# Channel attention on eight cores: another order of score products, values turned by picked columns, four batches of normalising

### What does this kernel compute?

```python
x = x + tanh(g_xattn[2]) * channel_attention(layernorm(x), ctx)
x = x + tanh(g_ffn[2]) * swiglu(layernorm(x))      # then causal attention and a ternary-weight MLP

def channel_attention(qkv, y):                     # 16 heads of 8 neighbouring tokens, 256 channels
    q = qkv.reshape(bs * 16, 8, 256)
    k = v = y.reshape(bs * 16, 8, 256)
    s = 1 / sqrt(sqrt(8))
    weight = softmax(einsum('bct,bcs->bts', q * s, k * s))   # 256 x 256 for each head
    return einsum('bts,bcs->bct', weight, v).reshape(bs, -1, 256)
```

### What does the change do?

The loop ends at the last maximum, and the last units are written out by hand. In a unit, both remaining score products for maxima come before the values; the fourth head's score product moves into the next unit, behind the rows of maxima. The copied values are turned by a product with 36 picked columns of the identity in place of a transpose of 128, and normalised in batches of units (0,1), (2,3), (4), (5,6,7). The values of the last two units have banks of the maxima. There are fewer fillers at the start and in the first units, none in steady units, and a few at the end. Most clips move behind the maxima, and four clips and two of the roundings move to SwiGLU, whose SiLU table is now loaded ahead by a small activation.

```diff
@@ -1098,6 +1098,8 @@
         self.norm = Norm(ph, g.stats, EPS)
         self.xn = ph.sb("xn", [P, NT, C])
         self.ps_x = [ph.ps(f"x{h}", [P, 2 * ROWS])[:, 0:ROWS] for h in range(CH)]
+        self.table = ph.sb("table", [P, 1])
+        self.late_clipped = ph.sem("late_clipped")
         self.late_rounded = ph.sem("late_rounded")
         self.xn_ready = ph.sem("xn_ready")
         self.xt_made = ph.sem("xt_made")
@@ -1112,15 +1114,26 @@
         for h in range(CH):
             dve.wait_ge(self.high_ready, h + 1)
             nc.vector.tensor_tensor(g.xl[:, h], self.ps_x[h], g.xh[:, h], ALU.subtract).then_inc(self.low_ready, 1)
+        for n in range(4):
+            w = weight_half(g.bit_raw, 4 + n // 2)
+            if n % 2 == 0:
+                nc.vector.tensor_scalar(w, w, g.gw_inv[:, 2:3], -1.0, ALU.mult, ALU.max).then_inc(self.late_clipped, 1)
+            else:
+                dve.wait_ge(self.late_clipped, n)
+                nc.vector.tensor_scalar(w, w, 1.0, MAGIC_ROUND, ALU.min, ALU.add).then_inc(self.late_clipped, 1)
 
     def scalar(self, act):
         nc, g = self.nc, self.g
-        for i in (4, 5):
+        for i in (2, 3):
             round_half(nc, g, i).then_inc(self.late_rounded, 1)
         for h in range(CH):
             act.wait_ge(self.xt_made, h + 1)
             nc.scalar.copy(g.xh[:, h], self.ps_x[h]).then_inc(self.high_ready, 1)
-        act.wait_ge(self.late_rounded, 2)
+        nc.scalar.activation(self.table[:], g.gates[:, 0:1], ACT.Silu)
+        for i in (4, 5):
+            act.wait_ge(self.late_clipped, 2 * (i - 3))
+            round_half(nc, g, i).then_inc(self.late_rounded, 1)
+        act.wait_ge(self.late_rounded, 4)
 
...
@@ -1371,6 +1384,8 @@
 MAXROW = 3 * HT
 VC = HT + 1
 NU = NT * NGRP
+SLOTS = 3
+BATCHES = ((0, 1), (2, 3), (4,), (5, 6, 7))
 
 
...
-    rec = ph.sb("rec", [P, 2, NBLK])
+    rec = ph.sb("rec", [P, 2, SLOTS * NBLK])
     table = ph.sb("table", [P, 1])
     at = ph.sb("at", [P, NT, 2, NGRP, NBLK, HT])
     ps_m = [ph.ps(f"m{i}", [P, 2, C]) for i in range(3)]
     ps_s = [ph.ps(f"s{i}", [P, 2, C]) for i in range(3)]
     ps_q = ph.ps("q", [P, 2, C])
     ps_o = ph.ps("o", [P, 2, C])
...
@@ -1441,6 +1457,13 @@
     def chunk(n):
         return slice(n * P, (n + 1) * P)
 
+    def summed(u):
+
+        return ps_o[:, u % 2] if u < NU - 2 else ps_m[NU - u][:, 0]
+
+    def batch_of(u):
+        return next(n for n, units in enumerate(BATCHES) if u in units)
+
     with nc.Block(no_gpsimd_drain=True) as block:
...
@@ -1489,7 +1512,7 @@
                 step(norm.apply(nc, q[:, r], g.x, r))
                 step(nc.vector.tensor_copy(qh[:, r], q[:, r]))
                 nc.vector.tensor_tensor(ql[:, r], q[:, r], qh[:, r], ALU.subtract).then_inc(q_ready, 1)
-            clips(0, 1, 2)
+            clips(0)
             dve.wait_ge(blanks_ready, 1)
             after = Steps(dve, at_steps)
 
@@ -1506,39 +1529,40 @@
                 wait(dve, s_made, entry(u - 2, NBLK - 1) + 1 if u > 1 else 0)
                 nc.vector.tensor_tensor(qs_max[:, u % 2], ps_q[:, 0], qs[:, r, grp], ALU.add).then_inc(qm_ready, 1)
 
-            def normalise(u):
-
-                r, grp = divmod(u, NGRP)
-                dve.wait_ge(ot_made, u + 1)
-                ot = ps_q[:, 1].rearrange("p (h m e) -> p h m e", h=2, m=NBLK)
-                after(nc.vector.reciprocal(rec[:], ot[:, :, :, HT]))
-                nc.vector.tensor_tensor(at[:, r, :, grp], ot[:, :, :, 0:HT],
-                                        rec[:].rearrange("p h (m o) -> p h m o", o=1)
-                                        .to_broadcast([P, 2, NBLK, HT]), ALU.mult).then_inc(at_ready, 1)
+            def normalise(n):
+
+                units = BATCHES[n]
+                r, grp = divmod(units[0], NGRP)
+                dve.wait_ge(ot_made, units[-1] + 1)
+                ot = ps_t[:, :, 0:len(units) * NBLK * VC].rearrange("p h (b e) -> p h b e", e=VC)
+                inv = rec[:, :, 0:len(units) * NBLK]
+                after(nc.vector.reciprocal(inv, ot[:, :, :, HT]))
+                nc.vector.tensor_tensor(at[:, r, :, grp:grp + len(units)].rearrange("p h g m e -> p h (g m) e"),
+                                        ot[:, :, :, 0:HT],
+                                        inv.rearrange("p h (b o) -> p h b o", o=1)
+                                        .to_broadcast([P, 2, len(units) * NBLK, HT]), ALU.mult).then_inc(at_ready, 1)
 
             def added(r):
                 dve.wait_ge(xt_made, r + 1)
                 add_tile(nc, dve, g, r, ps_m[r][:, 0], g.gates[:, 2:3], x_done, stats_done)
 
-            for k in range(NU + 4):
-                if k < NU:
-                    maximum(k, 0)
-                    maximum(k, 1)
-                if within(k - 1, NU):
+            for k in range(NU):
+                maximum(k, 0)
+                maximum(k, 1)
+                if k:
                     queries_with_max(k - 1)
-                if k < NU:
-                    maximum(k, 2)
-                if within(k - 4, NU):
-                    normalise(k - 4)
-                if k < NU:
-                    maximum(k, 3)
-                if k == NU:
-                    clips(3, 4, 5, 6)
-                if k == NU + 1:
-                    added(0)
-                    clips(7, 8)
-                if k == NU + 2:
-                    clips(9, 10, 11)
+                maximum(k, 2)
+                for n, units in enumerate(BATCHES):
+                    if units[-1] + 4 == k:
+                        normalise(n)
+                maximum(k, 3)
+            clips(1)
+            queries_with_max(NU - 1)
+            normalise(2)
+            clips(2)
+            added(0)
+            clips(3, 4, 5, 6, 7)
+            normalise(3)
             added(NT - 1)
             dve.wait_ge(stats_done, NT)
 
@@ -1563,11 +1587,11 @@
             def evacuate(u):
                 act.wait_ge(av_made, u + 1)
                 wait(act, ot_made, u - 1)
-                nc.scalar.copy(osb[:, u % 2], ps_o[:, u % 2]).then_inc(o_ready, 1)
-
-            def exponentials(u):
+                nc.scalar.copy(osb[:, u % 2], summed(u)).then_inc(o_ready, 1)
+
+            def exponentials(u, heads=range(NBLK)):
                 wait(act, av_made, u - 2)
-                for m in range(NBLK):
+                for m in heads:
                     e = entry(u, m)
                     act.wait_ge(s_made, e + 1)
                     nc.scalar.activation(prob[:, u % 3, m], ps_s[e % 3][:], ACT.Exp).then_inc(s_taken, 1)
@@ -1579,19 +1603,19 @@
                     round_half(nc, g, i).then_inc(rounded, 1)
 
             queries_taken(0)
-            for k in range(1, NU + 3):
+            for k in range(1, NU):
                 if within(k - 3, NU):
                     evacuate(k - 3)
-                if k - 1 < NU:
-                    exponentials(k - 1)
+                exponentials(k - 1)
                 if k == 1:
                     queries_taken(1)
-                if k == NU:
-                    round_weights(0)
-                if k == NU + 1:
-                    round_weights(1, 2)
-            round_weights(3)
-            act.wait_ge(rounded, 4)
+            exponentials(NU - 1, range(NBLK - 1))
+            evacuate(NU - 3)
+            exponentials(NU - 1, range(NBLK - 1, NBLK))
+            evacuate(NU - 2)
+            evacuate(NU - 1)
+            round_weights(0, 1)
+            act.wait_ge(rounded, 2)
 
         @block.tensor
         def _(pe):
@@ -1649,21 +1673,26 @@
                 for n in range(CH):
                     for m in range(NBLK):
                         b = r * BT + grp * NBLK * HT // TO + m * HT // TO
-                        ins = nc.tensor.matmul(ps_o[m * BLK:m * BLK + VC, u % 2], g.va[:, n, b, m % (TO // HT)],
+                        ins = nc.tensor.matmul(summed(u)[m * BLK:m * BLK + VC], g.va[:, n, b, m % (TO // HT)],
                                                prob[:, u % 3, m, n], start=(n == 0), stop=(n == CH - 1))
                 ins.then_inc(av_made, 1)
 
-            def transposed(u):
-
+            def turned(u):
+
+                n = batch_of(u)
+                slot = u - BATCHES[n][0]
                 pe.wait_ge(o_ready, u + 1)
-                wait(pe, at_ready, u)
-                for n in range(CH):
-                    ins = nc.tensor.transpose(ps_q[:, 1, chunk(n)], osb[:, u % 2, chunk(n)], g.ident[:])
+                if slot == 0:
+                    wait(pe, at_ready, n)
+                picked = g.ident[:].rearrange("p (m e) -> p m e", m=NBLK)[:, :, 0:VC]
+                for i in range(CH):
+                    dst = ps_t[:, i, slot * NBLK * VC:(slot + 1) * NBLK * VC].rearrange("p (m e) -> p m e", e=VC)
+                    ins = nc.tensor.matmul(dst, osb[:, u % 2, chunk(i)], picked, start=True, stop=True)
                 ins.then_inc(ot_made, 1)
 
             def result(r):
 
-                pe.wait_ge(at_ready, NGRP * (r + 1))
```

(67 more changed lines are left out.)

### Where does the old version spend its time?

One profiled execution on the slowest core, in us unless ns is written; L12 is line 12 of the kernel. 1 busy time (PEld: TensorE's weight loads), 2 busy tenths in 40 slices (PEclk: granted clock), 3 DMA queues, 4 the chain that ended last, 5 costly groups with the idle time before them and its releaser, 6 DMA issues. The chain is left out here.

```text
span 262.5 us, 6610 instructions; the slowest of 8 cores (260.1 to 262.5 us)
## 1 busy us (share of the span) xinstructions
PE 219.2 (83%) x2654; PEld 189.7 (72%) x2655; DVE 168.4 (64%) x397; ACT 133.7 (51%) x278; POOL 109.8 (42%) x115
## 2 busy tenths in 40 slices
PE   0058999899899979999998988877799789997962
PEld 0034589887789979999988865545599768886651
DVE  0699587555635677455547868869616555667893
ACT  1477470397144376466425066677645247832711
POOL 1386201396710199788701099500100178004640
PEclk9999999999999999999999999999999999999999
DMA  5999999996230035640003800000000140000001
GB/s 104 293 356 327 330 320 328 353 257 194 104 124 0 2 84 165 233 120 2 0 2 103 304 1 4 2 0 2 0 2 0 26 157 4 2 2 2 0 2 40
DMA packets 9293, 28.57 MB, mean 109 GB/s; under 512 B 1390, under 2 KB 2542, under 8 KB 8240
## 3 DMA queue, kind: packets, MB, share of 16 engines
q1 hardware_dynamic: 9024, 27.33, 32.5%
q0 software_dynamic: 240, 0.83, 1.1%
HBM read 27.90 MB, written 0.26 MB: 107 GB/s over the span
## 5 line engine op out<-in xcount | busy, mean ns | idle before, releaser
L1227 POOL TENSOR_TENSOR experts_low<-ahead_moe_raw,experts_high 128x768 fp32r<-128x768 f32 x18 | 34.9, 1949 | 21.3 <-ACT experts_high L1195 21.3
L163 PE MATMUL wkv_ps_free<-all_ones_bf 128*128 128x128 bf16 x304 | 21.1, 234 | 13.7 <-POOL wkv_shift L446 13.7
L163 PEld LDWEIGHTS wkv_ps_free<-all_ones_bf 128*128 128x128 bf16 x304 | 19.5, 105 | 16.6 <-issue 15.3
L1499 DVE TENSOR_REDUCE ca_neg_max<-ca_ps_m 128x2 fp32r<-128x512 f32 x32 | 20.5, 685 | 3.4 <-PE ca_ps_m L1619 3.4
L1573 ACT ACTIVATE ca_prob<-ca_ps_s 128x512 f32<-128x512 f32 x32 | 16.5, 603 | 9.0 <-PE ca_ps_s L1640 8.3
L1268 DVE TENSOR_TENSOR moe_hid_l<-moe_hid,moe_hid_h 128x512 fp32r<-128x512 f32 x13 | 13.8, 1062 | 8.9 <-ACT moe_hid_h L1218 8.9
L867 POOL TENSOR_TENSOR experts_low<-ahead_moe_raw,experts_high 128x768 fp32r<-128x768 f32 x8 | 16.3, 2060 | 1.2 <-DVE ret_yn L824 1.0
L1234 DVE TENSOR_TENSOR moe_silu<-moe_silu,moe_ps_u 128x512 f32<-128x512 f32 x13 | 8.9, 687 | 11.2 <-ACT moe_silu L1201 11.2
L1328 PE MATMUL moe_ps_y<-experts_high,moe_hid_h 128*128 128x256 f32 x52 | 14.8, 285 | 0.6 <-DVE moe_hid_l L1268 0.6
L1307 PE MATMUL moe_ps_g<-experts_xh,experts_high 128*128 128x256 f32 x52 | 14.2, 294 | 1.3 <-POOL experts_low L1227 1.3
L1195 ACT CAST experts_high<-ahead_moe_raw 128x768 fp32r<-128x768 f32 x18 | 14.9, 829 | 0.4 <-PE moe_ps_y L1328 0.4
(11 more groups left out here) (372 smaller groups left out, 667.8 us busy)
## 6 DMA issues: line engine op xcount, KB each, us to landing
ahead_moe_raw<-in_moe_w SPq DMA_DIRECT2D x13, 768.0 KB, 4.7
swi_w_swi_raw<-in_swi_w SPq DMA_DIRECT2D x1, 2304.0 KB, 9.5
wkv_xs<-in_x_all SPq DMA_DIRECT2D x4, 512.0 KB, 9.0
all_v<-in_ctx SPq DMA_DIRECT2D x2, 1024.0 KB, 13.6
all_vt<-in_ctx_t SPq DMA_DIRECT2D x1, 2048.0 KB, 24.6
all_bit_wq<-in_ca_k SPq DMA_DIRECT2D x1, 1024.0 KB, 18.1
ahead_ret_pack<-in_ret_pack SPq DMA_DIRECT2D x1, 1024.0 KB, 21.0
all_bit_raw<-in_bit_gate_w SPq DMA_DIRECT2D x1, 1024.0 KB, 23.6
```

What stands on the lines that cost most here:

```text
L163: nc.tensor.matmul(bank[:, 0:P], g.ones_bf[:], g.ones_bf[:], start=True, stop=True)
L1227: nc.gpsimd.tensor_tensor(g.low[:, t % ring], g.moe_raw[:, t % RAW], g.high[:, t % ring], ALU.subtract).then_inc(low_ready, 1)
L1499: nc.vector.tensor_reduce(neg_max[:, u % 2, :, m, MAXROW:MAXROW + 1], ps_m[(NBLK * u + m) % 3][:], AX.X, ALU.max, negate=True).then_inc(ma ...
```

### How long did it take before?

| | |
|---|---|
| median of 3 runs | 264.53 us (263.46 to 265.2) |
| the profiled execution | 264.37 us, span of its slowest core 262.5 us |
| spans of the other cores | 260.1 to 261.7 us, granted TensorE clock 0.984 to 1.000 |
| channel attention on core 0 | about 139.6 to 187.7 us, granted clock 1.00 |
| maxima, VectorE | 32 reductions, 20.5 us, idle before them 3.4 us |
| exponentials, ScalarE | 32, 16.5 us, idle before them 9.0 us |
| score products, TensorE | 64, 7.9 us, idle before them 5.4 us for an exponential |
| fillers in the stage, TensorE | 128 on the bank of the values, 84 on the banks of the maxima, 219 ns each, one every 59 ns or so |
| first SiLU table load of SwiGLU | starts at 194.67 us, 1.28 us |

### Faster or slower?

The kernel now needs 2.6% less time.

The changed kernel takes 257.01 us (median of 4 runs, 256.75 to 258.19) where the kernel before takes 264.0 us (263.09 to 265.2). The ratio is 0.9741 with a 95% interval of 0.9688 to 0.9794, so 5.4 to 8.2 us were gained. The profiled execution took 256.98 us.

A forecast was written before the change was run, and what follows sets the result against it. VectorE was taken to set channel attention's pace, held back by TensorE's order; start 1.5, first units 1.7, steady units 2.6, end 2.4 and SwiGLU zero sum to 8.2 us, 7.2 kept: 257.3 us, range 255.3 to 260.3.

The forecast's parts named there:

- Start: Channel attention up to the first maximum: 36 fillers, then four, and one clip let it begin near 144.2 us; gain 1.5 us.
- First units: First units of channel attention: shorter fillers and earlier maxima products cut VectorE's waits, one of 1.47 us; gain about 1.7 us.
- Five steady units: Steady loop units: moved fourth score product, fewer turned columns and normalisings bring 3.73 us to 3.2 each; gain 2.6 us.
- turning by 36 picked columns and normalising in batches: Steady units: most turned columns go and normalising, 0.45 us a unit, falls to every second; part of the 2.6 us.
- End: Last maximum to last statistics: own banks and one batch of three bring 13.1 us to 10.7; gain 2.4 us.
- SwiGLU: SwiGLU: added clips and roundings, 2.3 us of ScalarE before the first SiLU, against a 1.28 us table load gone; about zero.
- The rival: Channel attention: fewer fillers halve TensorE's clock for some 10 us, about 265 us; chances given: within 1% 0.05, slower 0.01.
- The allowance: Whole sum: 8.2 us cut to 7.2, since each wait uncovered may hand part to the next engine.

### Why was the prediction right, and where it was not?

The prediction was 257.3 us (255.3 to 260.3), and the kernel takes 257.01 us, a ratio of 0.9741 (0.9688 to 0.9794) to before. **The main cause is the order of TensorE's work in channel attention.** Both remaining score products for maxima stand ahead of the values, and the fourth head's score product stands in the next unit, where the exponential that frees its bank has long been done. With that order alone put back into the changed kernel, the stretch from first to last maximum takes 28.3 us in place of 25.35 on cores at full clock (29.6 before the change) and 33.3 to 34.7 us on three cores whose clock then fell, and the whole kernel, lengthened by that lower clock, takes 267.4 us. With the last units' turns and values put back into strict turn the stage takes 1.26 us more, so order, measured by one change at a time, is worth 4.2 of the 7.6 us that the stage gained. Fewer fillers are the second cause: those of the start and of the first units, put back into the changed kernel, cost 1.35 us before the first maximum and 1.29 us behind it.

- **Start, forecast 1.5 us: 1.34.** The forecast blamed fillers that outlast their wait, and three clips on VectorE. Each of the two alone holds the start back. With the long fillers put back into the changed kernel the first maximum comes after 6.11 us (4.76 in the changed one, 6.10 before); with the fillers cut in the kernel before, and its clips left, it comes after 5.77.
- **First units, forecast 1.7 us: 1.7. Five steady units, forecast 2.6 us: 2.6.** Up to the first maximum of the fourth unit 11.12 us became 9.46, and from there to the end of the last maximum 18.46 became 15.90. A steady unit went from 3.73 to 3.20 us, the 3.2 that was forecast. In the first units the fillers count most: the 24 in place of 12 in the second and third unit cost 1.3 us when put back, the order 0.45. In the steady units it is the order: 2.5 us when put back, as a wait of 0.56 to 0.63 us for an exponential then returns in them. The sum for the steady units is right in part by luck, since the next step was wrong in it.
- **Wrong: that turning by 36 picked columns and normalising in batches take work off the path.** The forecast counted the columns left out as TensorE's gain. The turn of a unit takes 0.63 us in place of 0.44, because the product runs as four instructions where two transposes did, and at the median none is shorter (279 ns against 277). The Trainium skill's page TensorE: Matmul & The Clock Gate (section Terms) speaks of a transpose mode on this chip that is "4× faster for FP32"; the trace agrees that the transpose is the cheaper of the two, though not with a factor of four. With whole transposes and unit-by-unit normalising put back into the changed kernel, a steady unit takes 3.09 us in place of 3.20, its stage takes 40.2 us in place of 41.0, and the one execution of that kernel took 255.86 us. This step was wrong in sign by 0.8 us, half of it behind the loop. What the batches alone do was not tried: in the changed kernel VectorE waits 0.38 us in a unit without normalising, so work taken off VectorE there gains nothing, but with whole transposes it has no wait left.
- **End, forecast 2.4 us: 2.04, for another reason in part.** The forecast named banks of their own and the batch of three. With the shared bank put back the end grows by 0.14 us only. What counts is that a unit's values are issued before the turn of the unit ahead, which waits for a copy: with the two put back into strict turn the end takes 12.19 us in place of 10.93. Fillers counted beside it: taking them from the kernel before brought its end from 12.97 to 12.02. Whole transposes and single normalisings made the end 0.41 us shorter, so columns and batch of three took back part of the gain.
- **SwiGLU, forecast zero: zero.** 19.85 us before and 19.89 after. The table load left the path and two roundings filled its place.
- **The rival: fewer fillers, lower clock, 265 us.** It did not come in the changed kernel, whose runs lie at 256.75 to 258.19 us; but it is a real mechanism, and the forecast named neither what kept it away nor that it was this close. With its fillers alone cut, the kernel before gets slower, 270.3 us, a ratio of 1.0208 (1.0175 to 1.024), though start and end get shorter. TensorE was busy 3.45 of 5 us at the start of the loop on a core of that run, and the granted clock then fell from full to 0.50 on all cores. In the changed kernel it is busy 4.8 to 5.0 of each 5 us of the loop, at 1.00. These are windows of its core 2: the stretch, its length, the busy us of TensorE, of its weight loads, of VectorE, ScalarE and GpSimd, then the granted clock, the DMA share and GB/s.

```profile
142.50:147.50 5.00, 4.84 (x59) 3.88 (x57) 4.80 (x9) 0.00 (x0) 0.00 (x0) 1.00 0.95 286
147.50:152.50 5.00, 4.84 (x50) 3.71 (x44) 3.78 (x7) 3.73 (x8) 2.71 (x3) 1.00 0.18 45
...
157.50:162.50 5.00, 5.00 (x62) 3.66 (x59) 4.58 (x10) 4.02 (x9) 4.84 (x5) 1.00 0.02 3
```

  The Trainium skill's page TensorE: Matmul & The Clock Gate (Part 1, What's actually happening) states that "the default state is throttled, and activity releases the throttle"; in their direction the two kernels agree with it, with 3.45 us busy ahead of the fall and 4.84 us in the same window at full clock. But the busy time of the profile does not tell by itself when the clock falls. With the loop's order put back one core was busy 4.47 of 5 us and lost the clock, and the kernel before, with all its fillers, kept it on core 2 through a window with 3.77 of 5 us:

```profile
157.50:162.50 5.00, 3.77 (x53) 2.50 (x48) 4.44 (x9) 3.63 (x9) 4.84 (x5) 1.00 0.01 3
```

  So the runs show that the cut in fillers costs the old order its full clock and leaves it to the new one; why that is stays open.
- **The allowance.** The terms came to 8.2 us and 1.0 was taken off, since a wait uncovered may hand part to the next engine. The stage gave 7.6: 0.2 is missing in the start and 0.4 in the end. The stretches outside of it, which vary from run to run, hid some 0.6 more. That the median came within 0.3 us of the forecast is luck to that extent.

### What carries over to other kernels?

An engine that runs one static program is made faster by moving a product behind the work that it need not hold up: list each wait that is issued ahead of ready work, and move the waiting product into the next round. Check pairs of such moves together: here the maxima products moved forward, with the waiting score product left in its place, made the loop 29.35 us, longer than the 28.3 with neither moved and the 25.35 with both. Look at the granted clock of all cores after each cut in fillers: the same few fillers kept it full in one order and lost it in the other. Where a small fp32 product is to replace a transpose, count instructions and not only columns: here half the instructions, each as long, were the cheaper choice.

### What did the runs show of the hardware that was not expected?

- Removing fillers cost the kernel before its full clock though no wait of TensorE in the start and the loop up to then was over 1.17 us; the clock fell to 0.50 for 13.6 to 23.9 us on each core of the profiled execution. With the loop's order put back, core 7 lost it at 147.7 us with no wait over 0.27 us in the 7 us ahead, while the kernel before kept it through waits of 0.65 us in every unit.
- The same program loses the clock on some cores and keeps it on others: with the loop's order put back, five cores took 28.3 to 28.4 us for the loop at full clock, and three 33.3 to 34.7 us. Executions of that kernel spread over 4 us, where the changed kernel's spread over 1.4.
- The last stage, which the change does not touch, comes in two lengths in both kernels. From its first instruction on VectorE to its last one it takes 22.6 us on the cores whose clock stayed full until then, and 23.6 us on those whose clock fell some 5 us before its end: five of eight cores before, four of eight after. Core 0 of the changed kernel is one of the latter; one of its last windows shows the lower level (granted clock 0.55):

```profile
245.00:250.00 5.00, 3.81 (x24) 2.37 (x22) 3.06 (x10) 1.38 (x3) 0.00 (x0) 0.55 0.08 26
```
